# Row scores of attention heads as pairs in 64-row tiles of TensorE

**Profile.** How to read it: one execution, slowest core, us unless ns; L and a number is a source line. 1 busy time by engine, 2 the same in 40 slices (tenths; PEclk the granted TensorE clock), 3 DMA queues, 4 the chain that set the end, 5 groups by cost and what they waited for, 6 DMA issues and landing times.

```text
span 713.5 us, 13034 instructions
## 1 busy us (share of the span) xinstructions
PE 670.9 (94%) x4218; PEld 289.4 (41%) x4218; DVE 525.2 (74%) x1444; ACT 457.4 (64%) x977; POOL 307.4 (43%) x675
## 2 busy tenths in 40 slices
PE   6889999899999999999999999999999999999995
PEld 3434454444543422434434334343443433433344
DVE  5666787868689888868777876886877787688025
ACT  2156757566566677685786677668578666666742
POOL 6444357063170360283273355428327344242444
PEclk9999999999999999999999999999999999999998
DMA  2772542925618218316413721621551352132010
GB/s 75 197 218 66 179 97 69 263 69 159 160 53 236 77 58 251 107 34 184 132 36 91 223 63 41 205 79 35 183 167 35 93 165 67 35 82 58 2 56 16
DMA packets 81788, 78.76 MB, mean 110 GB/s; under 512 B 6580, under 2 KB 78388, under 8 KB 81720
## 3 DMA queue, kind: packets, MB, share of 16 engines
q1 hardware_dynamic: 81618, 77.90, 38.3%
q10 hardware_dynamic: 102, 0.02, 0.0%
HBM read 44.81 MB, written 32.52 MB: 108 GB/s over the span
## 4 chain that ended last, share of the span: by engine, by line
PE 74%; DVE 8%; ACT 6%; DMA 4%; issue 3%; POOL 3%; SPq 2%; POOLq 0%; DVEq 0%; ACTq 0%
PE pv_ps L1046 21%; PE st_ps L1020 17%; PE shared L1002 17%; PE shared L1085 6%; PE shared L1096 4%; ACT probs L836 3%; DVE neg_max L1288 3%; PE shared L1089 3%; DMA qstk<-off_rows 2%; PE shared L1079 1%; PE shared L1073 1%; DMA k_scratch<-k_parts 1%; PE st_ps L1023 1%; ACT att_u L847 1%; DMA x_in<-in_x 1%
## 5 line engine op out<-in xcount | busy, mean ns | idle before, releaser
L836 ACT ACTIVATE probs<-st_ps 128x512 f32<-128x512 f32 (+3 forms) x768 | 372.8, 544 | 151.0 <-PE st_ps L1020 103.6
L1288 DVE TENSOR_REDUCE neg_max<-shared 128x1 f32<-128x512 f32 x512 | 327.0, 683 | 74.3 <-PE shared L1002 70.6
L1020 PE MATMUL st_ps<-qstk,kstk 75*128 75x512 bf16 (+3 forms) x768 | 257.1, 354 | 15.7 <-ACT probs L836 13.0
L1002 PE MATMUL shared<-kstk,qstk 72*128 72x512 bf16 (+3 forms) x752 | 239.4, 356 | 4.4 <-DMA kstk<-k_scratch 1.9
L1046 PE MATMUL pv_ps<-probs,vpad 128*32 128x512 f32 (+3 forms) x1536 | 185.0, 554 | 0.7 <-ACT probs L836 0.7
L1285 DVE CUSTOM_DVE_ANT_0 masked<-shared,mask_q 128x128 bf16<-128x128 f32 (+3 forms) x256 | 113.3, 486 | 39.0 <-PE shared L1002 36.9
L1002 PEld LDWEIGHTS shared<-kstk,qstk 72*128 72x128 bf16 x752 | 71.4, 98 | 164.9 <-DVE neg_max L1288 73.5
L1020 PEld LDWEIGHTS st_ps<-qstk,kstk 75*128 75x128 bf16 x768 | 74.4, 98 | 90.8 <-ACT probs L836 38.0
L668 POOL CAST max_cols<-neg_max 128x16 bf16<-128x16 f32 x48 | 9.4, 196 | 116.2 <-DVE neg_max L1288 74.9
L679 POOL TENSOR_SCALAR var_e<-mv 128x4 f32<-128x4 f32 x22 | 5.0, 227 | 120.6 <-DVE mv L1230 120.2
L1046 PEld LDWEIGHTS pv_ps<-probs,vpad 128*32 128x32 f32 x1536 | 30.2, 108 | 63.8 <-ACT probs L836 35.2
(11 more groups left out here) (183 smaller groups left out, 668.4 us busy)
## 6 DMA issues: line engine op xcount, KB each, us to landing
qstk<-q_scratch SPq DMA_DIRECT2D x48, 288.0 KB
kstk<-k_scratch SPq DMA_DIRECT2D x48, 288.0 KB
q_scratch<-q_parts SPq DMA_DIRECT2D x33, 384.0 KB, 3.4
k_scratch<-k_parts SPq DMA_DIRECT2D x33, 384.0 KB, 4.4
w_post<-in_w_exp SPq DMA_DIRECT2D x8, 579.5 KB, 5.1
rows_post<-in_rows_exp SPq DMA_DIRECT2D x8, 384.0 KB, 3.6
w_in<-in_w_exp SPq DMA_DIRECT2D x8, 193.0 KB, 4.4
q_scratch<-q_parts SPq DMA_DIRECT2D x6, 192.0 KB, 4.3
```

Of the source, the lines that this page charges most:

```text
L836: nc.scalar.activation(probs[:, tick % PBUF, slot, lo:S], st_ps[:, (NJ * tick + slot) % RING, lo:S], ACT.Exp, scale=SCALE).then_inc(exp_do ...
L1002: nc.tensor.matmul(dst[:, 0:keys], qstk[0:KROWS, h, t * P:(t + 1) * P], kstk[0:KROWS, h, 0:keys], start=True, stop=True).then_inc(s_full, 1)
L1020: ins = nc.tensor.matmul(st_ps[:, i % RING, lo:S], kstk[0:KALL, h, key * P:(key + 1) * P], qstk[0:KALL, h, lo:S], start=True, stop=(b.step ...
L1288: ins = v.tensor_reduce(found, scores, AX.X, ALU.max, negate=True)
```

**Timings so far.**

- time, median of 3 runs (lowest to highest): 716.54 us (715.1 to 720.23)
- profiled execution: time, span: 715.32 us, 713.5 us
- TensorE (PE) busy: 670.9 us, 94%
- VectorE (DVE) busy: 525.2 us, 74%
- ScalarE (ACT) busy: 457.4 us, 64%
- GpSimd (POOL) busy: 307.4 us, 43%
- PE's share of the chain that ended last: 74%
- DMA queue q1, share of 16 engines: 38.3%

**Task.**

```python
h = _layernorm(x) * (1 + ca) + sa                  # x is (4, 512, 128)
scores = einsum('bhqd,bhkd->bhqk', q, k) / scale   # 16 heads of 8
scores = where(causal, scores, -inf)
x = x + ga * (softmax(scores) @ v reshaped) @ Wmix ...
h = _layernorm(x) * (1 + cb) + sb
# 2 of 4 experts for each sequence, each a whole encoder layer:
attn = softmax(q @ k.T / scale)                    # not causal
x1 = _layernorm(h + attn @ v @ ow.T + ob)
x = x + gb * sum_e gate[e] * _layernorm(x1 + relu(x1 @ l1w.T + l1b) @ l2w.T + l2b)
```

**Change tried.** Row scores of two heads run as a pair. The even head's stack keeps 64 of its 72 rows (the ninth product of parts, least by least, is left out of row scores) in partitions 0 to 63, the odd head's 64 rows lie in partitions 64 to 127, and the two matmuls address the upper and lower half of the array. Key scores keep all rows: for odd heads they contract over 128 partitions, of which the unused ones of the queries are cleared to zero once, at the start. Loads of a stack become eight transfers in place of two, the stores of the parts four in place of three for each of q and k, and the rows of the maxima two in place of one. The order within a tick becomes: key scores 0, 1, 2, the pair 0/1, the products, key score 3, the pair 2/3.

```diff
+PAIRS = PARTS * PARTS - 1
+KTILE = PAIRS * HD
+OFF_ODD = KTILE - HD - PARTS
+LEAST = (slice(KTILE, KROWS), slice(KTILE - HD, KTILE))
+OFF = (slice(KROWS, KALL), slice(OFF_ODD, OFF_ODD + PARTS))
+MAIN = (slice(0, KTILE), slice(KTILE, P))
+WHOLE = (slice(0, KALL), slice(0, P))
...
-TENSOR_ORDER = (("T0",), ("T1", "S0", "S1", "T2", "P"), ("S2",), ("T3", "S3"))
+TENSOR_ORDER = (("T0",), ("T1", "T2", "S0", "P", "T3"), ("S2",), ())
...
-            eng.dma_start(qstk[KROWS:KALL, NJ * g:NJ * g + NJ, :], off_rows[:, g % 2, :]).then_inc(off_in[g], DMA)
+            for odd in range(2):
+                eng.dma_start(qstk[OFF[odd], heads_of(g, odd), :], off_rows[odd * n:odd * n + n, g % 2, :]).then_inc(off_in[g], DMA)
...
-                for dst, src in ((qstk, q_rows), (kstk, k_rows)):
-                    sp.dma_start(dst[0:KROWS, NJ * g:NJ * g + NJ, :], src[v % 2, g // 2, g % 2]).then_inc(stk_in[g], DMA)
+                for odd in range(2):
+                    heads = heads_of(g, odd)
+                    sp.dma_start(qstk[MAIN[odd], heads, :], rows_of(q_dram)[(*at, odd)]).then_inc(stk_in[g], DMA)
+                    sp.dma_start(kstk[MAIN[odd], heads, :], rows_of(k_dram)[(*at, odd)]).then_inc(stk_in[g], DMA)
+                for odd in range(2):
+                    heads = heads_of(g, odd)
+                    sp.dma_start(qstk[LEAST[odd], heads, :], least_of(q_least)[(*at, odd)]).then_inc(least_in[g], DMA)
+                    sp.dma_start(kstk[LEAST[odd], heads, :], least_of(k_least)[(*at, odd)]).then_inc(least_in[g], DMA)
...
+            def store_part(name, w, rows, i, parts, done):
...
+                copies = PARTS if i < last else PARTS - 1
+                sp.dma_start(dst, parts[rows, i, :].unsqueeze(1).to_broadcast([n, copies, S])).then_inc(done, DMA)
+                if i == last:
+                    sp.dma_start(least, parts[rows, i, :]).then_inc(done, DMA)
...
                         nc.gpsimd.memset(kstk[:, :, :].bitcast(F32), TWO_ONES).then_inc(kones_made, 1)
+                        nc.gpsimd.memset(odd_heads[MAIN[0], :, 1, :].bitcast(F32), 0.0).then_inc(kones_made, 1)
...
-                nc.tensor.matmul(dst[:, 0:keys], qstk[0:KROWS, h, t * P:(t + 1) * P], kstk[0:KROWS, h, 0:keys],
-                                 start=True, stop=True).then_inc(s_full, 1)
+                h = NJ * g + c // 2
                 wait_for_bank(("S", n))
+                wait_for_bank(("S", n + 1))
+                nc.tensor.matmul(even, qstk[0:KTILE, h, cols], kstk[0:KTILE, h, 0:keys], start=True, stop=True,
+                                 tile_position=(0, 0)).then_inc(s_full, 1)
+                nc.tensor.matmul(odd, qstk[KTILE:P, h + NJ // 2, cols], kstk[KTILE:P, h + NJ // 2, 0:keys], start=True, stop=True,
+                                 tile_position=(KTILE, 0)).then_inc(s_full, 1)
...
                     if key == 0 and j == 0:
-                        pe.wait_ge(off_in[g], (b.u + 1) * DMA)
+                        pe.wait_ge(least_in[g], least_after(b.u))
+                        pe.wait_ge(off_in[g], (b.u + 1) * 2 * DMA)
...
-                    h = NJ * g + j
-                    ins = nc.tensor.matmul(st_ps[:, i % RING, lo:S], kstk[0:KALL, h, key * P:(key + 1) * P],
-                                           qstk[0:KALL, h, lo:S], start=True, stop=(b.steps == "B"))
+                    h, rows = NJ * g + j % 2 * (NJ // 2) + j // 2, WHOLE[j % 2]
+                    ins = nc.tensor.matmul(st_ps[:, i % RING, lo:S], kstk[rows, h, key * P:(key + 1) * P],
+                                           qstk[rows, h, lo:S], start=True, stop=(b.steps == "B"))
```

More of the change, by code:

```diff
@@ L180, in slot_step @@
                     if op[0] == "S":
-                        self.users.append(("S", (b.u + 1) * NJ * TICKS + NJ * (tick - 8) + int(op[1])))
+                        n = (b.u + 1) * NJ * TICKS + NJ * (tick - 8) + int(op[1])
+                        self.users += [("S", n), ("S", n + 1)]
         def item(b, name):
@@ L239, in adaln_kernel @@
         k_parts = sb("k_parts", [P, PARTS, S], BF16)
-        neg_max = sb("neg_max", [P, 2, NJ, T])
-        max_r = sb("max_r", [P, 2, NJ, T])
+        neg_max = sb("neg_max", [P, 2, 2, NJ // 2 * T])
+        max_r = sb("max_r", [P, 2, 2, NJ // 2 * T])
         max_cols = sb("max_cols", [P, 2, P], BF16)
@@ L326, in adaln_kernel @@
         use = Shared()
+        odd_heads = qstk[:, :, :].rearrange("p (g jo jp) n -> p g jo (jp n)", g=NQ, jo=2)
         first_q, first_k = probs[:, 2, :, :], probs[:, 3, 0, :]
-        max_parts = max_cols[:, :, 0:PARTS * NJ * T].rearrange("p w (i j t) -> p w i j t", i=PARTS, j=NJ)
+        max_parts = max_cols[:, :, 0:PARTS * NJ * T].rearrange("p w (jo i r) -> p w i jo r", i=PARTS, jo=2)
         def bank(b, name):
@@ L336, in bank_tokens @@
             return bank(b, name).rearrange("p (t d) -> p t d", t=T)
-        scratch = [2, P, PARTS, PARTS, S]
-        q_dram = nc.dram_tensor("q_scratch", scratch, BF16).ap()
-        k_dram = nc.dram_tensor("k_scratch", scratch, BF16).ap()
+        q_dram = nc.dram_tensor("q_scratch", [2, P, PAIRS, S], BF16).ap()
+        k_dram = nc.dram_tensor("k_scratch", [2, P, PAIRS, S], BF16).ap()
+        q_least = nc.dram_tensor("q_least", [2, P, S], BF16).ap()
+        k_least = nc.dram_tensor("k_least", [2, P, S], BF16).ap()
         mod_dram = nc.dram_tensor("mod_scratch", [NB, 6 * D], F32).ap()
@@ L351, in tokens, with rows_of, least_of, heads_of @@
             return a.rearrange("(t p) d -> p t d", p=P)
-        q_rows = q_dram.rearrange("w (gp j sub d) a i n -> w gp sub (d a i) j n", gp=2, j=NJ, sub=2)
-        k_rows = k_dram.rearrange("w (gp j sub d) a i n -> w gp sub (d a i) j n", gp=2, j=NJ, sub=2)
+        def rows_of(dram):
+            return dram.rearrange("w (gp jp jo sub d) c n -> w gp sub jo (d c) jp n", gp=2, jp=NJ // 2, jo=2, sub=2)
+        def least_of(dram):
+            return dram.rearrange("w (gp jp jo sub d) n -> w gp sub jo d jp n", gp=2, jp=NJ // 2, jo=2, sub=2)
+        def heads_of(g, odd):
+            n = NJ * g + odd * NJ // 2
+            return slice(n, n + NJ // 2)
         consts_in = sem("consts_in")
@@ L396, in adaln_kernel @@
         stk_in = [sem(f"stk{g}_in") for g in range(NQ)]
+        least_in = [sem(f"least{g}_in") for g in range(NQ)]
         vpad_ready = sem("vpad_ready")
@@ L429, in adaln_kernel, with stk_after, least_after @@
         b_out = sem("b_out")
-        LOADS = {"qa": 2, "a_out": 3, "const": 5, "scr": 2 * PARTS}
+        LOADS = {"qa": 2, "a_out": 3, "const": 5, "scr": 2 * (PARTS + 1)}
+        def stk_after(v):
+            return (v + 1) * 4 * DMA
+        def least_after(v):
+            return (v + 1) * 4 * DMA
         def pb_after(w):
@@ L450, in load_off @@
             evicted(eng, b.u, f"off{g}")
-            eng.dma_start(qstk[KROWS:KALL, NJ * g:NJ * g + NJ, :], off_rows[:, g % 2, :]).then_inc(off_in[g], DMA)
+            if v == 0:
+                eng.wait_ge(kones_made, 2)
+            n = PARTS * NJ * T // 2
+            for odd in range(2):
+                eng.dma_start(qstk[OFF[odd], heads_of(g, odd), :], off_rows[odd * n:odd * n + n, g % 2, :]).then_inc(off_in[g], DMA)
         def wait(eng, s, value):
@@ L505, in load_stack, with store_parts @@
                     sp.wait_ge(scr_out, (v + 1) * LOADS["scr"] * DMA)
-                for dst, src in ((qstk, q_rows), (kstk, k_rows)):
-                    sp.dma_start(dst[0:KROWS, NJ * g:NJ * g + NJ, :], src[v % 2, g // 2, g % 2]).then_inc(stk_in[g], DMA)
-            def store_parts(b, name, dram, parts):
+                at = (v % 2, g // 2, g % 2)
+                for odd in range(2):
[7 more added lines that the diff above has]
+            def store_part(name, w, rows, i, parts, done):
+                n = rows.stop - rows.start
+                last = PARTS - 1
+                if name == "q":
+                    dst, least = q_dram[w, rows, i:PAIRS:PARTS, :], q_least[w, rows, :]
+                else:
+                    dst, least = k_dram[w, rows, i * PARTS:min(i * PARTS + PARTS, PAIRS), :], k_least[w, rows, :]
+                copies = PARTS if i < last else PARTS - 1
+                sp.dma_start(dst, parts[rows, i, :].unsqueeze(1).to_broadcast([n, copies, S])).then_inc(done, DMA)
+                if i == last:
+                    sp.dma_start(least, parts[rows, i, :]).then_inc(done, DMA)
+            def store_parts(b, name, parts):
                 v = b.u + 2
                 for g in range(NQ):
-                    wait(sp, stk_in[g], (v - 1) * 2 * DMA)
+                    if v > 1:
+                        sp.wait_ge(stk_in[g], stk_after(v - 2))
+                        sp.wait_ge(least_in[g], least_after(v - 2))
                 for i in range(PARTS):
@@ L518, in store_parts @@
                         sp.wait_ge((part_ready if i == 1 else split)[name], v + 1)
-                    dst = dram[v % 2, :, :, i, :] if name == "q" else dram[v % 2, :, i, :, :]
```

(49 more changed lines are left out.)

**Effect.** The kernel now needs 3.7% more time.

The change made the kernel slower: 743.88 us (741.12 to 745.38) against 715.91 us, a ratio of 1.037 with a 95% interval of 1.032 to 1.043. The profiled execution took 745.38 us, its span is 743.7 us, and the mean granted clock of TensorE in it was 0.977 of full speed, where the profiled execution before has 0.995. Over all executions on record it was 0.977 to 0.986 after and 0.982 to 0.995 before.

What follows compares the result with a forecast made beforehand. TensorE, busy 94% of the span, was taken to set the time. From 716.5 us, minus 22 saved by the pairs in both layers, plus 8 for clear, transfers and waits for ScalarE, gave about 703 us, range 672 to 726.

Steps and rivals of the forecast that it cites:

- The step on transfers: In the opening: a clear of the odd stacks and more, smaller transfers cost perhaps 4 us.
- The step on the order: Within a tick: the third key score stands earlier, so waits for ScalarE, 13.0 us in all, may grow some 4 us.
- The step on the switches: Second layer's ticks: tiled-mode switches cost about 0.09 and 0.10 us; pairs still save 0.15 us a tick, 19 us over 128.
- The way to a slower end: At each pair: two exposed weight loads make switches cost 0.15 us or more; with later stacks, about 728 us.

**Why the prediction was wrong.**

The prediction was 703 us, 13 us faster, with 672 to 726 us as its range; the kernel took 743.9 us, 28 us slower than the 715.9 us of before.

**The main cause.** Two parts of the change that were there to make the pairs possible cost about 17 us each by themselves and 28 us together, and the pairs give almost nothing back. With only the transfers cut into smaller ones (eight loads for a stack in place of two, eight stores in place of six, two loads of maxima in place of one) the kernel before took 734.1 us, against 717.1 us measured with it (the ratio's interval, 1.014 to 1.025, leaves 10 to 18 us). With only the new order within a tick it took 732.9 us against 715.7 us. With both, and the clear of the odd stacks, but row scores unpaired, it took 745.7 us, and with the pairs 743.9 us, which that measurement can't tell apart.

**The step on transfers failed.** The prediction put them and the clear at 4 us, all in the opening, and at nothing behind it. For the opening that was near: with the transfers alone the first exponential came 5.0 us later. Behind the opening they cost another 15 us in the profiled execution, 6.7 us in the first four units, 5.4 us in the sixth and the rest mostly at the end. The bytes did not change (77.9 MB); the number of issues did. SyncE issues a unit's transfers one after the other, and the eight issues of a stack take 4.3 us (295.8 to 300.1 us in the trace) where two took 1.5 us at the same place before (279.15 to 280.69 us); SyncE's records add up to 397 us instead of 203 us. At the turn from one unit to the next, the loads of the rows for the unit that is finished stand behind such a stack. At the longest stop the last of them was issued 10.2 us behind the stack's first load, where it was 6.6 us before. So they landed late, GpSimd waited for them before it split the next group's maxima, and TensorE waited for GpSimd: 13.5 us in all instead of 3.8 us, in one place 3.9 us. Around the longest stop TensorE was granted half its clock for some microseconds, 0.55 on average in the window behind it; around stops of 1.5 and 1.1 us it kept its full clock. So a queue that had only 2% of the chain before was what TensorE came to wait for at these turns: when the stack's issues were moved behind the rows' loads, the wait for GpSimd fell from 14.3 to 3.4 us and a wait for the stack rose from 4.9 to 17.9 us; when the stacks were loaded for the first unit only (later units then score with its queries and keys), the stops at these turns vanished and the time fell by 16 to 18 us. That last run also takes away the loads' traffic. That it is the issues and not the traffic rests on the cut transfers alone, which move the same bytes in 6% more packets, and on the landing times: the load that GpSimd waits for took 5.8 us from issue to landing, the median before and after. How much of the loss in the first four units comes by the same path is not shown; with the transfers alone the longest waits behind the first stack's are for the rows of the maxima (2.0 and 2.7 us).

**The step on the order failed in its size.** The prediction saw that the third key score (key score 2) moved forward would wait for ScalarE, and gave it 4 us; it did not look at the fourth (key score 3), which moves too. The order alone cost 17 us. It raised TensorE's wait for ScalarE by 8.9 us (13.0 to 21.9 us). The clock is not the reason for the rest: three executions with this order took 732.4 to 733.4 us at a mean clock of 0.991 to 0.994, and the kernel before took 715.2 to 715.9 us at 0.993. It was not the spacing of the key scores alone. A tick's work is spread over four slots, with items of other units between. TensorE now issues key score 3 in its second slot instead of the fourth, ahead of the items that stand there, while ScalarE still takes these items ahead of the exponentials of key scores 2 and 3. So ScalarE waits longer for an item that TensorE issues only behind the products and key score 3, with an exponential ready to be taken: 0.74 us instead of 0.20 us in the tick that lost most (4.77 us instead of 4.08 us). With the order alone its waits for the turned (transposed) maxima grew from 13.7 to 19.3 us and those for the turned attention output from 14.0 to 21.8 us. With a ring of three banks, a late exponential then holds up a key score of the next round. That chain is read from the trace; no run changed ScalarE's order to match.

**The step on the switches held, but per tick it was worth half.** The prediction said that a switch between full-array and tiled matmuls costs 0.09 to 0.10 us each way, so that a pair ahead of the products saves 0.12 us and one between key scores 0.03 us, 0.15 us a tick. The trace after shows 0.32 us for a matmul or pair that ends in a switch, and 0.22 us for one that doesn't. A key score and two serial row scores between key scores take 3 x 0.22 = 0.66 us, and 0.32 + 0.32 = 0.64 us with a pair; ahead of the products it is 0.22 + 0.22 + 0.31 = 0.75 us without a pair and 0.64 us with one. The pairs start 0.01 us apart and do overlap. The Trainium skill (TensorEngine Tiling (Array Packing), Key Properties) says that a change of the tiling mode drains the engine, where a change of the tile alone does not; this trace agrees, with 0.10 us for each change into and out of 64-row tiles, though it doesn't tell the drain from the weight load, which starts only with its matmul there. But the prediction took the tick that it read, 2.84 us long and full of TensorE, for all 128; a unit took 59.4 us, 3.7 us a tick. With the pairs a unit of 16 ticks fell from 60.7 to 59.6 us, 0.07 us a tick: eight ticks were 0.11 to 0.12 us shorter, the other eight differed by less than 0.1 us either way. That is about 9 us over eight units where 19 us were forecast. In the total even that was hidden: the units with stops got longer by what the shorter ones saved (with pairs, 65.9, 61.1 and 63.1 us for three of them, and 65.2, 60.7 and 60.7 us without).

**The way to a slower end was named for the wrong reason.** It was put at 728 us, from costlier switches and two weight loads at each pair, with later stacks only as an aside. The switches cost what was forecast; the later loads and the order did it.

**The clear.** It held TensorE back by 5.6 us, and the granted clock in the window from 20 to 24 us was 0.50. Moved out of the way, it gained nothing, because the cut transfers by themselves made the first exponential as late (45.4 us, against 40.4 us before and 46.8 us with both). Two delays in the same stretch do not add up.

What stays open is how much of the loss the same loads would cost if another engine issued half of them; that was not tried.

**What to carry to other kernels.**

Count the transfers of a change and not only its bytes: where one engine issues them all, look for what stands behind them in its order, and add up the issue times in the stretch where the queue is fullest. Before matmuls are packed into tiles, take the cost of a switch from the gaps around tiled matmuls that the kernel already has, and set it against the one matmul that each pair saves; here 0.10 us in and 0.10 us out ate nearly all of 0.22 us. And an order on one engine is half of a pair: when a producer's order changes, look at whether its consumer still takes the pieces in the same order.

**What the runs showed of the hardware that was not expected.**

A short stop of TensorE can cost twice. In the window with the stop of 3.9 us that ended at 314.5 us and in the one behind it the granted clock was 0.60 and 0.55; around the stop of 2.0 us that ended at 558.7 us it was 0.82 and 0.76, and around those of 1.5 and 1.1 us (437.5 and 680.2 us) 1.00. Over the whole profiled execution the mean was 0.977 against 0.995, which is 34 us at half clock against 7 us, if all of the loss is time at the lower level; the other executions of the changed kernel had 0.979 to 0.986.

VectorE's small operations took several times as long while GpSimd worked. In the opening after the change, the timeline shows GpSimd's two clears (L776, L777), VectorE's operations on 4 partitions beside them, and TensorE's first row scores, which waited for VectorE:

```profile
10.39 3.51 POOL L776 MEMSET kstk<- 128x4096 f32 x1
13.84 1.80 POOL L777 MEMSET qstk<- 64x2048 f32 x1
...
12.03 3.75 DVE L1314 TENSOR_SCALAR mod_a<-mod 4x256 f32<-4x256 f32 x1
...
17.10 1.13 DVE L1317 TENSOR_SCALAR mod_s<-mod 4x256 f32<-4x256 f32 x1
...
21.22 11.23 PE L1050 MATMUL shared<-probs 128*128 128x128 f32 x32 [5.63 <-DVE probs L1369]
```

The operation of L1314 ended at 15.78 us, 0.14 us after the second clear (13.84 + 1.80 = 15.64). Before the change the same one took 1.84 us and ended 0.14 us after the only clear, and the one of L1317 took 0.28 us, with GpSimd idle beside it, instead of 1.13 us. The Trainium skill (SBUF — State Buffer, Who interferes with whom) says that VectorE in its two-port modes and GpSimd contend for a shared pair of ports, and that whoever comes second is blocked for the other's whole instruction; the end of the operation before the change agrees with it. After the change the second clear, which started 1.81 us after the operation, held it too; of that the section says nothing. Whether these operations ran in such a mode no trace here shows.
